# The casts of Q into bf16 parts, batches 1 to 3 of the first attention: GpSimd in place of ScalarE

### Which function is being tuned?

```python
q = _to_heads(plin(xm, w_q, b_q))
k = _to_heads(plin(xm, w_k, b_k))
v = _to_heads(plin(xm, w_v, b_v))
qt, kt, vt = (logmap0(q), logmap0(k), logmap0(v))
scores = jnp.einsum('bhqd,bhkd->bhqk', qt, kt) / math.sqrt(HD)
attn = jax.nn.softmax(scores, axis=-1)
out_h = expmap0(jnp.einsum('bhqk,bhkd->bhqd', attn, vt))
```

### What does the change do?

Q's casts for `k == 0`, batches 1 to 3, leave ScalarE's queue. GpSimd makes them in its own `parts1` and `parts2`, each followed by a wait of GpSimd for its own cast; its waits for `first_part0` and `second_part0` are then only needed for batch 0 and for the second attention, with the counts moved to match. K's casts, the subtractions and `ORDER` stay.

```diff
--- before.py
+++ after.py
@@ -445,9 +445,20 @@
                     for i in range(3):
                         c.do(g.tensor_copy(stack[:, 1, ts, :, MASK_ROW + i:MASK_ROW + i + 1].rearrange("p t h o -> p t (h o)"),
                                            bc(mask3[:, i, tiles(b)], 2, H)))
+                if k == 0 and b > 0:
+                    pool.wait_ge(s["qk_ready0"], 2 * b + 2)
+                    if b >= HB:
+                        ring.wait_full(pool, "stacks", 0, b - HB, 2 * RT - 1)
+                        ring.wait_full(pool, "stacks", 0, b - HB, 2 * RT - 2)
+                    places = stack[:, 0, ts].rearrange("p t h (k d) -> p (t h) k d", d=HD)[:, :, 0:3, :]
+                    c.do(g.tensor_copy(places, bc(QK[:, 0, tiles(b), :].rearrange("p t (h d) -> p (t h) d", d=HD), 2, 3)))
+                    c.settle()
                 for i in range(2):
                     part1 = 0 if i == 0 else 1
-                    pool.wait_ge(s[f"first_part{i}"], n // 2 + 1)
+                    if i == 1:
+                        pool.wait_ge(s["first_part1"], n // 2 + 1)
+                    elif k == 1 or b == 0:
+                        pool.wait_ge(s["first_part0"], b + 2 if k == 1 else 1)
                     c.do(g.tensor_tensor(resid[:, i, tiles(b), :].rearrange("p t (h d) -> p (t h) d", d=HD),
                                          QK[:, i, tiles(b), :].rearrange("p t (h d) -> p (t h) d", d=HD),
                                          stack[:, i, ts, :, HD * part1:HD * part1 + HD].rearrange("p t h d -> p (t h) d"),
@@ -458,7 +469,15 @@
                 n, ts = 2 * (k * B + b), tiles(b % HB)
                 for i in range(2):
                     part2, part3 = (3, 5) if i == 0 else (2, 0)
-                    pool.wait_ge(s[f"second_part{i}"], n // 2 + 1)
+                    if i == 1:
+                        pool.wait_ge(s["second_part1"], n // 2 + 1)
+                    elif k == 1 or b == 0:
+                        pool.wait_ge(s["second_part0"], b + 2 if k == 1 else 1)
+                    else:
+                        pool.wait_ge(s["first_rest"], n + 1)
+                        places = stack[:, 0, ts].rearrange("p t h (k d) -> p (t h) k d", d=HD)[:, :, 3:5, :]
+                        c.do(g.tensor_copy(places, bc(resid[:, 0, tiles(b), :].rearrange("p t (h d) -> p (t h) d", d=HD), 2, 2)))
+                        c.settle()
                     c.do(g.tensor_tensor(stack[:, i, ts, :, HD * part3:HD * part3 + HD].rearrange("p t h d -> p (t h) d"),
                                          resid[:, i, tiles(b), :].rearrange("p t (h d) -> p (t h) d", d=HD),
                                          stack[:, i, ts, :, HD * part2:HD * part2 + HD].rearrange("p t h d -> p (t h) d"),
@@ -613,11 +632,13 @@
 
             def parts1(k, b):
 
+                if k == 0 and b > 0:
+                    return
                 ts = tiles(b % HB)
                 act.wait_ge(s[f"qk_ready{k}"], 2 * b + 2)
-                if k == 0 and b == 0:
+                if k == 0:
                     act.wait_ge(s["pads_made"], PADS)
-                if k == 1 or b >= HB:
+                else:
 
                     before = (k, b - HB) if b >= HB else (0, b + HB)
                     ring.wait_full(act, "stacks", *before, 2 * RT - 1)
```

### What did one profiled run look like?

How to read it: one execution, slowest core, us unless ns; L and a number is a source line. 1 busy time by engine, 2 the same in 40 slices (tenths; PEclk the granted TensorE clock), 3 DMA queues, 4 the chain that set the end, 5 groups by cost and what they waited for, 6 DMA issues and landing times.

```text
span 253.0 us, 4843 instructions
## 1 busy us (share of the span) xinstructions
PE 192.9 (76%) x1681; PEld 117.1 (46%) x1681; DVE 183.1 (72%) x629; ACT 151.5 (60%) x299; POOL 80.8 (32%) x127
## 2 busy tenths in 40 slices
PE   0279687878998538208899988998998878898893
PEld 0156464344573437107596325464433543454372
DVE  2746979784886866586756984899988998793452
ACT  4253789999988648245624615683017863719950
POOL 4412405053202117223230040470005952426840
PEclk9999999999999855655556999999999999999999
DMA  6593000000000000000000000000000000000002
GB/s 202 139 260 89 0 3 1 3 3 0 3 1 3 0 0 1 1 1 3 0 0 1 0 0 3 0 1 3 0 0 6 0 8 0 3 25 5 5 1 65
DMA packets 8684, 5.29 MB, mean 21 GB/s; under 512 B 1774, under 2 KB 8276, under 8 KB 8660
## 3 DMA queue, kind: packets, MB, share of 16 engines
q1 hardware_dynamic: 8584, 4.95, 7.2%
q10 hardware_dynamic: 76, 0.02, 0.0%
HBM read 4.35 MB, written 0.52 MB: 19 GB/s over the span
## 4 chain that ended last, share of the span: by engine, by line
PE 36%; DVE 34%; ACT 13%; issue 7%; POOL 6%; DMA 1%; DVEq 0%; ACTq 0%
ACT PT L651 7%; DVE mword L1594 7%; PE PS L895 4%; PE PS L1048 3%; PE PS L850 3%; PE PS L909 2%; PE PS L833 2%; POOL root_y L472 2%; PE PS L812 2%; ACT stackT L640 2%; PE PS L1087 2%; PE PS L873 1%; DMA x<-in_x 1%; DVE u L1411 1%; PE PS L987 1%
## 5 line engine op out<-in xcount | busy, mean ns | idle before, releaser
L651 ACT ACTIVATE PT<-PS 128x1024 f32<-128x1024 f32 (+1 forms) x64 | 55.2, 925 | 1.3 <-PE PS L873 1.2
L895 PE MATMUL PS<-PT,V 128*32 128x256 f32 (+1 forms) x512 | 30.8, 358 | 5.6 <-POOL PT L512 2.9
L472 POOL TENSOR_TENSOR root_y<-root_s,minus_half 128x4 f32<-128x4 f32 (+1 forms) x14 | 15.9, 1136 | 47.9 <-DVE root_s L1148 36.7
L1594 DVE TENSOR_REDUCE mword<-PS 128x6 f32<-128x768 f32 x32 | 28.9, 948 | 2.3 <-PE PS L1087 2.3
L512 POOL TENSOR_SCALAR_AFFINE_SELECT PT<-PT 128x512 f32<-128x512 f32 x32 | 20.8, 655 | 20.3 <-ACT PT L651 19.5
L873 PE MATMUL PS<-stackT 48*128 48x256 bf16 (+2 forms) x256 | 21.1, 260 | 6.9 <-ACT PT L651 4.3
L451 POOL TENSOR_TENSOR raw<-QK,stack 128x256 f32<-128x256 f32 x16 | 11.3, 714 | 33.4 <-ACT stack L626 30.1
L895 PEld LDWEIGHTS PS<-PT,V 128*32 128x32 f32 x512 | 13.6, 109 | 17.5 <-POOL PT L512 5.2
L873 PEld LDWEIGHTS PS<-stackT 48*128 48x128 bf16 (+1 forms) x256 | 8.2, 94 | 22.0 <-ACT PT L651 11.9
L850 PE MATMUL PS<-ident,stack 128*128 128x128 bf16 x256 | 15.7, 219 | 1.6 <-POOL stack L462 1.6
L519 POOL TENSOR_TENSOR root_y<-root_s,minus_half 128x8 f32<-128x8 f32 x4 | 6.6, 1643 | 32.3 <-DVE root_s L1424 32.3
(11 more groups left out here) (267 smaller groups left out, 447.4 us busy)
## 6 DMA issues: line engine op xcount, KB each, us to landing
x<-in_x SPq DMA_DIRECT2D x1, 512.0 KB, 3.7
raw<-in_L_cond_rw SPq DMA_DIRECT2D x2, 256.0 KB, 4.8
out<-x SPq DMA_DIRECT2D x4, 128.0 KB, 1.9
OT<-in_L_cond_w_ada SPq DMA_DIRECT2D x1, 384.0 KB, 4.3
bias<-in_L_cond_b_ada SPq DMA_DIRECT2D x1, 384.0 KB, 5.6
raw<-in_L_cond_sw SPq DMA_DIRECT2D x3, 128.0 KB, 5.8
wf<-in_L_cond_w_f SPq DMA_DIRECT2D x1, 256.0 KB, 3.8
w<-in_L_cond_w_f SPq DMA_DIRECT2D x1, 256.0 KB, 3.8
```

The lines of the kernel that those rows point to most:

```text
L472: c.do(g.tensor_tensor(roots(root_y, h), roots(root_s, h), minus_half[:, 0:n], ALU.pow), s["root_answered"])
L651: c.do(a.activation(PT[:, i % NPT, :, 0:width], pbanks(name, b, gr, j)[:, :, 0:width], ACT.Exp, scale=INV_SQRT_HD), pair.emptied_by(name, ...
L895: m = t_.matmul(PS[32 * j:32 * j + 32, RING + ring.place(*use), q0:S], V[:, RT * b + kc, 4 * gr + j, :], PT[:, i % NPT, j % 2, kc * S:kc * ...
L1594: c.do(v.tensor_reduce(mword[:, b, :, 2 * ch:2 * ch + 2].rearrange("p k e -> p e k"), src[:, :, 0:3 * P].rearrange("p e (k n) -> p e k n", ...
```

### How long did it take before?

| what | value |
|---|---|
| time, median of 3 (lowest to highest) | 256.49 us (254.38 to 256.65) |
| profiled execution: its own time / its span | 254.75 us / 253.0 us |
| PE busy | 192.9 us (76%) |
| DVE busy | 183.1 us (72%) |
| ACT busy | 151.5 us (60%) |
| POOL busy | 80.8 us (32%) |
| chain that ended last, by engine | PE 36%, DVE 34%, ACT 13%, issue 7%, POOL 6% |

### Faster or slower?

Run time went up by 1.4%.

| kernel | median us | lowest to highest | ratio to before, 95% interval |
|---|---|---|---|
| before, beside the first four runs of the change | 256.57 | 254.38 to 257.31 | |
| changed, first four runs | 259.54 | 257.94 to 262.03 | 1.0135 [1.0073, 1.0198] |
| before, beside twelve later runs of the change | 256.40 | 254.25 to 258.97 | |
| changed, twelve later runs | 258.01 | 256.66 to 263.25 | 1.0065 [1.0030, 1.0100] |

Both measurements put the changed kernel slower, by 1.4% and by 0.7%; together their intervals run from 0.3% to 2.0%. The ratios leave out the few executions in which the chip's slower state disturbed the run; the medians and the extremes hold them.

A forecast was written before the change was run, and what follows sets the result against it. The prediction took ScalarE to bound the kernel around the change. Batch 1's +0.4, batch 2's +0.3 and batch 3's -0.5 summed to about +0.2 us, giving 256.8 us, with a range of 254.6 to 258.6 us.

The forecast's parts named there:

- ScalarE bounds the stretch: Batch 0's transposes to the last scores: ScalarE's queue sets the pace; the change takes 4.4 us of Q casts from it.
- The GpSimd casts cost 0.98 and 0.66 us, or 2.0 and 1.3 us: Q casts of 768 and 512 elements on GpSimd, at its mask's 1.28 ns an element or its subtraction's 2.6 ns.
- Batch 1 late by 0.4 to 1.0 us: After VectorE's K cast, GpSimd's second cast and two subtractions run in series, ending at 43.2 us against 42.83 before.
- Batch 2 is alike: Transposes already waited for GpSimd's last subtraction at 55.36; ScalarE's saving becomes a wait, 0 to 0.6 us late.
- Batch 3 gives back up to 0.63 us: Only in batch 3 has GpSimd slack; there ScalarE's missing 0.63 us comes back at most whole, summed as -0.5 us.
- The other side: VectorE's K casts come earlier, GpSimd casts run at the mask's rate, ScalarE regains most of 4.4 us: 253 us.
- The sum, +0.2 us: Batches 1 to 3 together: +0.4 + 0.3 - 0.5, about +0.2 us, up to +1.5 us with slow casts.

### Why was the prediction wrong?

The prediction was 256.8 us, in a range of 254.6 to 258.6 us. The changed kernel took 259.54 us over its first four executions, outside the range, and 258.01 us over twelve later ones, inside it. In the traces the change costs 1.10 us in the first attention, where +0.2 us was forecast: it had the cost of two steps wrong, the cast of batch 2 and what batch 3 gives back. With these right the same sum would have given 257.6 to 257.7 us. That the first four executions fell outside the range goes beyond these steps: their mean clocks were 0.880 to 0.893, against up to 0.906 in before, and how much of that is chance stays open (below).

**The main cause.** It accounts for 0.65 of the 1.10 us. GpSimd's new cast of Q of batch 2 runs into VectorE's products with two SBUF inputs and holds them up: the fourth product for Q and K took 1.04 us instead of 0.42 us, and the first V product 0.89 us instead of 0.42 us. VectorE's cast of K won 0.4 us of this back, and the transposes of batch 2 came 0.65 us later behind those of batch 1. The block of the Q and K product alone is not enough: with all casts on ScalarE and one unused cast on GpSimd at the same place, that product took the same 1.04 us, the V products ran free, and the transposes came only 0.04 us late. With 0.45 us from GpSimd's longer chain in batch 1, the transposes of batch 2 came 1.10 us late, counted from batch 0's. With that one cast put back on ScalarE the 0.65 us were gone (12.38 us from batch 1's transposes to batch 2's, 12.43 us before, 13.08 us changed); with the cast on GpSimd started after the V products, 0.49 of the 1.10 us were gone.

**Step by step.**

- *ScalarE bounds the stretch, and loses 4.4 us of casts; behind a later transposed stack it waits.* Right in the size of the casts, and right that busy time would turn into waiting. But then GpSimd and VectorE, in front of TensorE, bound batches 1 and 2: its waits between 36 and 70 us rose from 1.1 to 5.6 us, the longest, 3.1 us, in front of batch 2's turned stack.
- *The GpSimd casts cost 0.98 and 0.66 us, or 2.0 and 1.3 us.* The lower pair, from the 1.28 ns an element of GpSimd's mask, held: 0.95 and 0.61 us. Of the 0.95 us some 0.13 us are a wait for a product of VectorE; where none ran, the cast took 0.82 us.
- *Batch 1 late by 0.4 to 1.0 us, because the second cast and two subtractions follow in series.* It was 0.45 us, with some luck: GpSimd's last subtraction ended 0.54 us late, and 0.14 us of that came from VectorE's K cast, late because a copy from SBUF ahead of it took 0.55 instead of 0.41 us while GpSimd's first subtraction ran, now earlier. TensorE, still busy in before when the stack was ready, absorbed 0.09 us.
- *Batch 2 is alike, 0 to 0.6 us late, entered as 0.3 us.* This step failed. It added up GpSimd's queue and took VectorE's pace as given. The trace of before had the sign: the K cast of batch 2 took 0.96 us when it met GpSimd's subtraction and 0.56 and 0.55 us in batches 0 and 1. GpSimd's cast would start at the moment when VectorE had two more QK products and two V products to make. It cost 0.65 us where 0.3 us was entered.
- *Batch 3 gives back up to 0.63 us, entered as 0.5 us.* This step failed too, and by the larger amount: nothing came back, and batch 3's transposes are 1.10 us late as batch 2's are. ScalarE does reach the second pair of exponentials of batch 2 0.53 us closer to the first (1.82 us instead of 2.35 us), but its next two steps are both 1.89 us behind those of before, which is 1.10 us counted from batch 0: its square of the attention starts at 65.07 us against 63.18 us, after a wait of 0.42 us for VectorE, and its next exponentials at 65.65 against 63.76 us. So TensorE and VectorE, not ScalarE, set these.
- *The other side: VectorE's K casts come earlier, and the time is 253 us.* They came later; batch 2's ended 0.90 us later counted from batch 0's transposes.
- *The sum, +0.2 us.* Added to 256.49 us it gives 256.7 us, not 256.8 us, which changes nothing. Up to GpSimd's root near 85 us, the one that stands 53.34 us behind batch 0's transposes in before, the change cost 1.10 us (54.44 us). Nothing of it was given back on the way.

**The rest of the measured loss.** The two traces differ by 3.8 us of span. Batch 0, before the change acts, is 0.79 us late; the change adds 1.10 us up to 87 us; the stretch from there to the second attention's first subtraction (161.06 us in before, 164.12 us after) adds 1.17 us, and the last part 0.74 us. In the last part the changed kernel's granted clock was 0.94 where before had 0.99, busy times and clock by stretch:

```profile
164.00:257.00 93.00, 75.03 (x827) 40.29 (x826) 67.54 (x158) 46.99 (x78) 35.54 (x59) 0.99 0.03 8
```

```profile
164.00:257.00 93.00, 81.46 (x834) 42.67 (x833) 68.96 (x170) 49.41 (x82) 37.88 (x63) 0.94 0.03 8
```

TensorE is busy 6.4 us longer there with the same work, at 1.2 GHz in more of the time. Such intervals come in the kernel before as well: its executions had mean clocks of 0.866 to 0.906. The prediction's range was made from three times of before and left too little for them. At an equal mean clock of 0.893 the changed kernel was only 0.75 us slower. Whether the change also brings low intervals more often is open: no execution of 16 reached a mean clock of 0.905, and before did in 15 of the 54 beside these runs. The kernel with a delay of 0.68 us and no casts moved did not either in 12; with five of the six casts on GpSimd two of ten executions did, and with all six, one of them started later, one of ten. No run changed the clock alone. The 1.10 us are a local delay, shown by the traces; that they are the whole of the change's own loss is not shown, and the ratios, 1.0065 [1.0030, 1.0100] and 1.0135 [1.0073, 1.0198], are compatible with some more.

### What carries over to other kernels?

Before moving an operation to an idle GpSimd, look at what VectorE does at the time when it will run: a product with two SBUF inputs, or a cast from SBUF, stood still here until the GpSimd instruction in front of it ended (1.04 us instead of 0.42 us, 0.96 us instead of 0.55 us), and if VectorE feeds the same chain the move can cost more than it saves. Look also at who has the last word: an engine spared work in front of a transfer that another engine releases only waits longer, as ScalarE did here, 4.4 us spared and 4.5 us more waited. Compare traces from a point just ahead of the change, since start and clock move the rest by several times what the change does.

### What did the runs show of the hardware?

A block between VectorE and GpSimd can be paid back one instruction later: with the unused cast, VectorE's product lost 0.62 us, and its next cast, which had been blocked for 0.42 us in before, then took 0.54 us instead of 0.96 us, and the transposes came only 0.04 us late, as GpSimd's last step waited for ScalarE anyway. So counting collisions can overstate their cost; what matters is when the last instruction of the chain ends. The block works both ways: GpSimd's cast of 768 elements took 0.95 us where a product of VectorE was already running, and 0.82 us where none was. And the same kernel, in 31 executions, had mean granted clocks from 0.872 to 0.906 and times from 253.59 to 259.23 us, so that four executions were too few to size a change of 0.7%.
